# Attention output kept transposed, with sums and rows moved by DMA

### What does this kernel compute?

```python
q = (norm(x) @ Wq + bq).reshape(B, Lq, nh, dh)
k, v = split(source @ Wkv + bkv)            # source: x itself or the context
scores = jnp.einsum('bqhd,bkhd->bhqk', q, k) / jnp.sqrt(jnp.float32(dh))
attn = jax.nn.softmax(scores, axis=-1)      # L3 cross: masked context tokens are left out
out = jnp.einsum('bhqk,bkhd->bqhd', attn, v).reshape(B, Lq, H)
x = x + gate * (out @ Wp + bp)              # cross-attention: no gate
```

### What was edited?

The accumulator's copy stays transposed. SyncE moves its 16 output rows and its 16 rows of sums by eight DMAs per job into two arrays laid out as the projection's left operand; the array of sums reuses the memory of the layer's input. The transpositions, the small reciprocal and the product per job are gone, and so are the second transposition and the value bias in `project_heads`. For heads 0 to 7 VectorE inverts the sums in four pieces of 512 columns, behind four groups of job 19, and Pool multiplies. For heads 8 to 15 VectorE does both, the first half of the tokens at the end of the attention stage and the second in the projection stage. Pool adds the value bias as it spreads each head's values, multiplies weights and bias by the gate, and adds the output bias to x. The projection uses eight PSUM banks in place of four. `TURNS` is reordered.

```diff
-TURNS = {13: "ASSVASSAVSSAVASSAVSSAVASSVASVSSAVASSVASSVASSOVSMASSAVSSAV",
-         16: "SSAVSASSVSAVSSAVSSAVSSAVSSAVSSAVSSASVASVSSASVSAVSSOVSSMASAVSVASSVA"}
+TURNS = {13: "ASSVASVASSSAVASSVASSAVSSAVASSVASSVASSAVSSAVMSSVASASVSSAV",
+         16: "SSAVASSSAVSASVASSVASSVASSVASSVASSVASSVASSVASSVASSVSVSSMAVSSAVSSAV"}
...
-            elif turn == "O":
-                if j:
-                    group("out", j - 1, 0, 1)
...
-    group("out", JOBS - 1, 0, 1)
...
-def attention(nc, g, name, n, out, kvT, xT, ranges, w, bias, brow, group, part, v_all, keep=None, mask_row=None, also=()):
+def attention(nc, g, name, n, oT, sums, o_in, kvT, xT, ranges, w, bias, brow, group, part, v_all, vbias, v_loaded, p_in, pbias, gate=None, keep=None, mask_row=None):
...
-                ("mparts", [P, 2, 2, CH], F16), ("mt", [4 * CH, 2, P], F16), ("o_t", [P, BANK // 2], F32), ("rs", [P, 2, CH * 2], F32),
+                ("mparts", [P, 2, 2, CH], F16), ("mt", [4 * CH, 2, P], F16), ("o_t", [P, 2, 2 * P], F32),
...
+        def out_rows(sp, j):
+
+            h, half = j // 2, j % 2
+            of, to = slice(h % 8 * DH, (h % 8 + 1) * DH), slice(half * QROWS, (half + 1) * QROWS)
+            sp.wait_ge(s.acc_out, j + 1)
+            for dst, at in ((oT, 0), (sums, DH)):
+                for i in range(4):
+                    sp.dma_start(dst[of, h // 8, half * QROWS + i * 2 * P:half * QROWS + (i + 1) * 2 * P],
+                                 b.o_t[32 * i + at:32 * i + at + DH, j % 2, :]).then_inc(o_in[j % 2], 16)
...
-                start_loads(nc, sp, other)
+            start_loads(nc, sp, p_in)
             for j in range(JOBS):
                 max_rows(sp, j)
+                if j >= 2:
+                    out_rows(sp, j - 2)
...
+            for j in range(JOBS - 2, JOBS):
+                out_rows(sp, j)
             sp.wait_ge(s.m_in, 32 * JOBS)
...
             def values(h):
                 if h >= 2:
                     pool.wait_ge(s.pv, NT * 2 * (h - 1))
-                nc.gpsimd.tensor_copy(b.v[:, h % 2, :, 0:DH], v_all[:, h, 0:NT, :]).then_inc(s.v_in, 1)
-                pool.wait_ge(s.v_in, h + 1)
+                o = b.v[:, h % 2, :, 0:DH]
+                nc.gpsimd.tensor_tensor(o, v_all[:, h, 0:NT, :], vbias[:, h * DH:(h + 1) * DH].unsqueeze(1).broadcast_to([P, NT, DH]), ALU.add).then_inc(s.v_in, 1)
+                pool.wait_ge(s.v_in, VSTEPS * h + 1)
+                if keep is not None:
+                    nc.gpsimd.tensor_tensor(o, o, keep[:, 0:NT].unsqueeze(2).broadcast_to([P, NT, DH]), ALU.mult).then_inc(s.v_in, 1)
+                    pool.wait_ge(s.v_in, VSTEPS * h + 2)
 
             for i in range(EARLY, FIRST):
                 split_block(i)
             pool.wait_ge(s.evac, 1 + max(at for at, (kind, _) in enumerate(pieces) if kind == "value"))
+            loaded(pool, v_loaded)
             values(0)
             for i in range(FIRST, 2 * HALF):
                 split_block(i)
-            for h in range(1, NH):
+            values(1)
+            loaded(pool, p_in)
+            if gate is not None:
+                for k in range(KC):
+                    nc.gpsimd.tensor_tensor(w[:, 3, k, :], w[:, 3, k, :], gate[:, :], ALU.mult).then_inc(s.gated, 1)
+                nc.gpsimd.tensor_tensor(pbias[:, :], pbias[:, :], gate[:, :], ALU.mult).then_inc(s.gated, 1)
+                pool.wait_ge(s.gated, KC + 1)
+            for t in range(TT):
+                nc.gpsimd.tensor_tensor(g.x[:, t, :], g.x[:, t, :], pbias[:, :], ALU.add).then_inc(s.biased, 1)
+                pool.wait_ge(s.biased, t + 1)
+            for h in range(2, NH):
                 values(h)
+                if h == 10:
+                    for q in range(4):
+                        of = slice(q * BANK, (q + 1) * BANK)
+                        pool.wait_ge(s.inverse, q + 1)
+                        nc.gpsimd.tensor_tensor(oT[:, 0, of], oT[:, 0, of], sums[:, 0, of], ALU.mult).then_inc(s.scaled, 1)
+                        pool.wait_ge(s.scaled, q + 1)
 
...
-                elif gr.kind == "max":
+                else:
                     pe.wait_ge(s.split, 2 * (gr.job + 1))
                     nc.tensor.transpose(b.ring[0:4 * CH, gr.bank, 0:P // 2].bitcast(F16), b.mparts[:, :, :, :].rearrange("p u i t -> p (u i t)"),
                                         g.ident_h[:, :]).then_inc(s.ring_in, 1)
-                else:
-                    pe.wait_ge(s.acc_out, gr.job + 1)
-                    for c in range(2):
-                        mm = nc.tensor.transpose(b.ring[:, gr.bank, c * P:(c + 1) * P], b.o_t[:, c * P:(c + 1) * P], g.ident[:, :])
-                    mm.then_inc(s.ring_in, 1)
...
             def copy_acc(j):
                 act.wait_ge(s.pv, (j + 1) * NT)
-                if j:
-                    act.wait_ge(s.ring_in, incs_of["out", j - 1])
-                nc.scalar.activation(b.o_t[:, :], b.acc[:, 0:2 * P], ACT.Copy).then_inc(s.acc_out, 1)
+                if j >= 2:
+                    act.wait_ge(o_in[j % 2], OUT * (j // 2))
+                nc.scalar.activation(b.o_t[:, j % 2, :], b.acc[:, 0:2 * P], ACT.Copy).then_inc(s.acc_out, 1)
 
...
-            def normalise(j, bank):
-                h, half = j // 2, j % 2
-                tv = b.ring[:, bank, 0:2 * P].rearrange("p (c i d) -> p c i d", c=2, i=4)
-                rs = b.rs[:, j % 2, :].rearrange("p (c i) -> p c i", c=2)
-                nc.vector.reciprocal(rs, tv[:, :, :, DH]).then_inc(s.rsum, 1)
-                dve.wait_ge(s.rsum, j + 1)
-                o = out[:, 8 * half:8 * (half + 1), h * DH:(h + 1) * DH].rearrange("p (i c) d -> p c i d", i=4)
-                nc.vector.tensor_tensor(o, tv[:, :, :, 0:DH], rs.unsqueeze(3).broadcast_to([P, 2, 4, DH]), ALU.mult).then_inc(s.ring_out, 1)
+            def invert(q):
+
+                if q == 0:
+                    for i in range(2):
+                        dve.wait_ge(o_in[i], OUT * NH // 2)
+                nc.vector.reciprocal(sums[:, 0, q * BANK:(q + 1) * BANK], sums[:, 0, q * BANK:(q + 1) * BANK]).then_inc(s.inverse, 1)
 
             at, of = 3, None
             for gr in groups:
@@ -827,27 +847,32 @@
...
+                else:
                     if gr.job >= 2:
                         dve.wait_ge(s.m_in, 32 * (gr.job - 1))
                     nc.vector.tensor_copy(b.mt[:, gr.job % 2, :], b.ring[0:4 * CH, gr.bank, 0:P // 2].bitcast(F16)).then_inc(s.ring_out, 1)
-                else:
...
+                if gr.kind == "chunk" and gr.job == 19 and gr.at % 4 == 0 and 8 <= gr.at < 24:
+                    invert(gr.at // 4 - 2)
                 if at < 3:
                     split_max(of, at)
                     at += 1
                 if gr.kind == "chunk" and gr.at + gr.count == CHUNKS:
                     at, of = 0, gr.job
-
-
-
-
-def project_heads(nc, g, name, src, vbias, w, biasb, group, next_eps, gate=None, also=()):
-
-    NB, TB = 4, 4
-    jobs = [(q, k) for q in range(TT // 4) for k in range(KC)]
-    with stage(nc, name, ["turned", "out_dve", "out_act", "ready", "gated", "biased", "done"] + STAT_SEMS,
-               [("t", [P, KC, TOK], F32)], [("ps", [P, NB, BANK], F32), ("tp", [P, TB, BANK], F32)]) as (s, b, block):
+            dve.wait_ge(o_in[0], OUT * NH)
+            nc.vector.reciprocal(sums[:, 1, 0:QROWS], sums[:, 1, 0:QROWS]).then_inc(s.inverse, 1)
+            dve.wait_ge(s.inverse, 5)
+            nc.vector.tensor_tensor(oT[:, 1, 0:QROWS], oT[:, 1, 0:QROWS], sums[:, 1, 0:QROWS], ALU.mult).then_inc(s.scaled, 1)
+
+
+
+
+def project_heads(nc, g, name, oT, sums, o_in, w, next_eps, also=()):
+
+    NB = 8
+    OUT = 8 * 16
+    HALFT = TT // 2
+    with stage(nc, name, ["inverse", "scaled", "ready", "done"] + STAT_SEMS, [],
+               [("ps", [P, NB, BANK], F32)]) as (s, b, block):
         @block.sync
         def _(sp):
             for other in also:
@@ -855,19 +880,18 @@
 
         @block.vector
         def _(dve):
-            loaded(dve, group)
-            if gate is not None:
...
+            def scale(q):
+                of = slice(q * BANK, (q + 1) * BANK)
+                nc.vector.reciprocal(sums[:, 1, of], sums[:, 1, of]).then_inc(s.inverse, 1)
+                dve.wait_ge(s.inverse, q - 1)
+                nc.vector.tensor_tensor(oT[:, 1, of], oT[:, 1, of], sums[:, 1, of], ALU.mult).then_inc(s.scaled, 1)
+
             for t in range(TT + 2):
+                if t == 3:
+                    dve.wait_ge(o_in[1], OUT * NH)
+                    scale(2)
+                if t == 5:
+                    scale(3)
                 if t < TT:
                     dve.wait_ge(s.ready, t + 1)
                     nc.vector.tensor_tensor(g.x[:, t, :], g.x[:, t, :], b.ps[:, t % NB, 0:D], ALU.add).then_inc(s.done, 1)
@@ -876,36 +900,17 @@
 
         @block.scalar
         def _(act):
...
             finish_statistics_act(nc, g, act, s)
 
         @block.tensor
         def _(pe):
...
             for t in range(TT):
```

(71 more changed lines are left out.)

### Where does the old version spend its time?

The page is one execution under the profiler, slowest core; times in us unless marked ns, Lnnn a source line. Parts: engine busy times, 40 slices in busy tenths (PEclk is TensorE's granted clock), DMA queues, the critical chain, the costliest instruction groups (busy, mean ns, idle before and its releaser), DMA issues. The chain is left out here.

```text
span 4399.4 us, 84468 instructions
## 1 busy us (share of the span) xinstructions
PE 4086.2 (93%) x32618; PEld 1613.3 (37%) x32618; DVE 3215.2 (73%) x4710; ACT 3078.3 (70%) x5269; POOL 156.8 (4%) x230
## 2 busy tenths in 40 slices
PE   6899998999997999998899998989999988999989
PEld 3232326545563222224333334632222233322246
DVE  5899974432036999996699996169999966998860
ACT  2899992221114999996599996149999965999961
POOL 1000000000002000000100000020000011000000
PEclk9899998999999999999999999989999999999999
DMA  2000001001001000000000001010000000000000
GB/s 64 11 18 17 16 11 39 2 9 48 0 0 22 18 16 15 18 18 9 18 16 15 18 18 36 1 22 18 16 14 18 18 9 19 16 16 16 18 23 20
DMA packets 87673, 78.62 MB, mean 18 GB/s; under 512 B 42514, under 2 KB 75747, under 8 KB 87272
## 3 DMA queue, kind: packets, MB, share of 16 engines
q1 hardware_dynamic: 86312, 72.11, 7.0%
q10 hardware_dynamic: 960, 1.10, 0.2%
HBM read 27.29 MB, written 2.10 MB: 7 GB/s over the span
## 5 line engine op out<-in xcount | busy, mean ns | idle before, releaser
L727 ACT ACTIVATE L2sat_p<-L2sat_s,L2sat_alpha 128x512 f32<-128x512 f32 x1024 | 613.1, 691 | 19.7 <-PE L2sat_s L641 19.5
L727 ACT ACTIVATE L3sat_p<-L3sat_s,L3sat_alpha 128x512 f32<-128x512 f32 x1024 | 613.1, 691 | 19.7 <-PE L3sat_s L641 19.5
L829 DVE TENSOR_REDUCE L3sat_mx<-L3sat_ring 128x2 f32<-128x1024 f32 x512 | 591.9, 1218 | 33.8 <-PE L3sat_ring L621 29.2
L829 DVE TENSOR_REDUCE L2sat_mx<-L2sat_ring 128x2 f32<-128x1024 f32 x512 | 591.8, 1218 | 33.7 <-PE L2sat_ring L621 29.1
L727 ACT ACTIVATE L3cat_p<-L3cat_s,L3cat_alpha 128x512 f32<-128x512 f32 (+1 forms) x832 | 507.4, 690 | 39.4 <-PE L3cat_s L641 35.9
L727 ACT ACTIVATE L0at_p<-L0at_s,L0at_alpha 128x512 f32<-128x512 f32 (+1 forms) x832 | 507.6, 690 | 38.5 <-PE L0at_s L641 35.1
L829 DVE TENSOR_REDUCE L3cat_mx<-L3cat_ring 128x2 f32<-128x802 f32 x512 | 481.2, 987 | 66.1 <-PE L3cat_ring L621 54.6
L727 ACT ACTIVATE L2cat_p<-L2cat_s,L2cat_alpha 128x512 f32<-128x512 f32 (+1 forms) x832 | 507.0, 690 | 32.1 <-PE L2cat_s L641 28.5
L829 DVE TENSOR_REDUCE L0at_mx<-L0at_ring 128x2 f32<-128x802 f32 x512 | 481.3, 987 | 65.1 <-PE L0at_ring L621 53.7
L829 DVE TENSOR_REDUCE L2cat_mx<-L2cat_ring 128x2 f32<-128x802 f32 x512 | 481.5, 987 | 58.5 <-PE L2cat_ring L621 46.6
L652 PE MATMUL L3sat_acc<-L3sat_p,L3sat_v 128*32 128x256 f32 x4096 | 328.0, 392 | 2.0 <-ACT L3sat_p L727 1.8
(11 more groups left out here) (509 smaller groups left out, 4921.8 us busy)
## 6 DMA issues: line engine op xcount, KB each, us to landing
L2sat_k<-L2s_part SPq DMA_DIRECT2D x93, 64.0 KB, 2.3
L3sat_k<-L3s_part SPq DMA_DIRECT2D x93, 64.0 KB, 2.3
L0at_k<-L_part SPq DMA_DIRECT2D x93, 50.0 KB, 2.2
L2cat_k<-L2c_part SPq DMA_DIRECT2D x93, 50.0 KB, 2.2
L3cat_k<-L3c_part SPq DMA_DIRECT2D x93, 50.0 KB, 2.2
L_w<-in_L_xcond_e_w SPq DMA_DIRECT2D x3, 1536.0 KB, 11.7
L0at_q<-L_part SPq DMA_DIRECT2D x189, 16.0 KB, 1.8
L2sat_q<-L2s_part SPq DMA_DIRECT2D x189, 16.0 KB, 1.8
```

Source lines behind the costliest of these rows:

```text
L727: nc.scalar.activation(b.p[0:rows, tile_at % PB, u, :], b.s[0:rows, unit % 3, :], ACT.Exp, scale=b.alpha[0:rows, 2:3]).then_inc(s.probs, 1)
L829: nc.vector.tensor_reduce(b.mx[:, gr.job % 2, gr.at:gr.at + gr.count], b.ring[:, gr.bank:gr.bank + gr.count, 0:WIDE], AX.X, ALU.max).then_ ...
```

### What were the times without the change?

| what | value |
|---|---|
| median of 3 runs | 4405.34 us (4404.16 to 4405.45) |
| the profiled execution's own time | 4401.15 us |
| its span in the trace | 4399.4 us |
| granted TensorE clock, mean over the span | 0.972 |
| PE busy | 4086.2 us (93%) |
| DVE (VectorE) busy | 3215.2 us (73%) |
| ACT (ScalarE) busy | 3078.3 us (70%) |
| POOL (GpSimd) busy | 156.8 us (4%) |

### What did the forecast say?

The prediction took self-attention to be bound by three engines full at once, with more to win in cross-attention. From 4405 us, -79 (jobs), +49 (reciprocals) and +7 (stage ends) gave -23 us: 4382 us, range 4338 to 4416.

### What happened to the run time?

New time over old: 1.0888, so slower.

The changed kernel takes 4797.33 us (4789.9 to 4800.22), the kernel before 4405.3 us: a ratio of 1.0888, 95% interval 1.0869 to 1.0907, or 392 us more. The prediction was 4382 us with a range of 4338 to 4416.

The account below looks back on a forecast made before the run.

Parts of the forecast that it names:

- SyncE's load: All attention jobs: SyncE's load, about 12 of 17 to 20 us per job, was taken to cost no time.
- The saving per job: Output transposes, small reciprocal and product removed: 0.35 us per self-attention job, 0.6 us per cross-attention job, 79 us in all.
- The bound of 17 us per self-attention stage: Self-attention: ScalarE waits only 17.3 us for scores, so TensorE savings can return no more than about 17 us per stage.
- The four long reciprocals: Inside each attention stage: 2.9 us each, charged 2.2 us in cross-attention and 2.7 us in self-attention, 49 us in all.
- the forecast's other case: Whole kernel: credit halves to 40 us, twenty reciprocals stall the ring fully, 58 us; about 4430 us; slower given 0.16.
- The end of a stage: Last accumulator copy to statistics' end: issues and reciprocals in, transposes and bias addition out, about +1.5 us per stage, 7 in all.
- the forecast of 23 us less: Whole kernel: sum of -79, +49 and +7 us, giving 4382 us; faster by over 0.2% given 0.66.

### Why was the prediction wrong?

**The step that failed: that SyncE's load, about 12 of 17 to 20 us per job, lies beside the path.** It does not, and this is the whole loss. SyncE issues one DMA after another, about 0.63 us from start to start. Eight new ones per job stood ahead of the eighteen that load the next head's keys and queries. TensorE starts that head's maxima about half a job after that job's maxima are sent and needs twelve of the loads; in the cross-attention stages it already waited for them before the change. In one job of L2 self-attention, for instance, it was ready for them at 1933.1 us, 10.3 us after SyncE turned to the new issues at 1922.8 us. The twelve loads alone take about 8.7 us to land (11 x 0.63 us until the last is issued, 1.8 us more until it lands), but 5.1 us of new issues came first, and the wait was 3.6 us. Over the five stages it waited 347.8 us, against 45.9 us, and the mean granted clock fell from 0.972 to 0.911. With every transfer kept and only the places in SyncE's queue changed, so that the sixteen for two jobs are issued in the one of them without loads, the kernel took 4401.18 us in place of 4797.33. With only the four issues of the sums moved behind the loads it took 4604.82 us; with all eight behind them 4537.55 us, as the next maxima's two issues were then late in the cross-attention stages. Eight copies that nobody reads, added at the same place to the kernel before, took it from 4413 to 4715.64 us, though they held the queue for only 3.7 us per job. The prediction compared a sum of issue times with a job's length; what counts is when the twelfth load is issued against when it is needed. The queue misses its deadlines at a mean load of about 24 us (2 x 1.4 for the maxima, 16 x 0.63 for the row transfers, 18 x 0.63 for the loads) in two cross-attention jobs of about 33 us.

The page "DMA: Bandwidth & Descriptors" of the Trainium skill, section "Rules for kernel authors", says that spreading DMAs over SP, ACT and GpSimd brings no bandwidth and only saves sequencer issue time. Here issue time was the scarce thing: the packets of the queue that carries these transfers took 8.5% of the DMA engines' time, and the order of issues set the end. A kernel with the transfers on another engine's queue was not tried, so no run here shows what that would save.

**The half clock was not in the sum.** A job with a load took about 6.1 us longer in L2 self-attention than the 19.17 us of its neighbours, though TensorE's wait in it was only 4.0 us (56.4 us in 14 waits). The other 2 us go with the stretch behind a wait in which the granted clock is 0.50. Over the whole kernel, putting the transfers in the job without loads took away 293 us of these waits (347.8 to 54.4 us) and 396 us of time, while the mean granted clock rose from 0.911 to 0.951. No run changed the clock alone, but in the kernel before with the eight added copies one wait of 2.15 us was followed by 16 us at 0.50 without another gap, and that job took 29.1 us in place of 19.9. Why the low clock lasted 6 us behind one wait and 16 behind another was not examined.

**The saving per job: right in kind, too small.** For the transpositions and the small reciprocal and product that are gone, 0.35 us per job were credited in self-attention and 0.6 us in cross-attention. Jobs without a load went from 19.90 to 19.17 us and from 16.34 to 15.64 us, so 0.73 and 0.70 us; what the new order of turns gave of it was not set apart. The bound of 17 us per self-attention stage, read from ScalarE's waits, did not hold: in 31 jobs 0.73 us give 23 us. With the transfers in the jobs without loads ScalarE was busy 605.7 us with its 1024 exponentials there against 613.1 us before, though the mean of one rose from 691 to 708 ns; why was not examined.

**The four long reciprocals: right in kind, under-sized.** The reciprocals of 128x512 that VectorE does inside each attention stage were estimated at 2.9 us each, of which 2.2 or 2.7 us were charged, so 9 to 11 us per stage. They take 3.33 us, and in VectorE's timeline of the changed kernel two groups of maxima and one reciprocal alternate with no gap:

```profile
1873.16 3.33 DVE L839 RECIPROCAL L2s_xT<-L2s_xT 128x512 f32<-128x512 f32 x1
1876.42 2.27 DVE L849 TENSOR_REDUCE L2sat_mx<-L2sat_ring 128x2 f32<-128x1024 f32 x2
1878.62 3.33 DVE L839 RECIPROCAL L2s_xT<-L2s_xT 128x512 f32<-128x512 f32 x1
1881.88 2.27 DVE L849 TENSOR_REDUCE L2sat_mx<-L2sat_ring 128x2 f32<-128x1024 f32 x2
```

All 13.3 us fall between groups of maxima. With the transfers in the jobs without loads, where nothing else disturbs them, the two jobs around them took 52.9 us in L2 self-attention in place of 38.3, so 14.5 us more; in L2 cross-attention they took 45.6 us, 12.8 more than their neighbours. So the ring was held for about their full length, as the forecast's other case had it (58 us in all, at its price of 2.9 us each); no run took them out.

**The end of a stage: mis-sized.** From the last copy of the accumulator to the end of the next norm's statistics, +1.5 us per stage were forecast. It is 31.0 us in place of 23.8 in L2 self-attention. The forecast's terms (4.7 us of issues and two reciprocals with products at 3.6 us come in, the bias addition of 4.42 us and the transpositions go, which took TensorE 3.9 us) already add up to +3.6 us. Measured, the eight issues of the last job hold the stage open for 5 us and VectorE spends 8 us on the reciprocals and products. TensorE also starts the projection at a granted clock of 0.50: its first 32 records take 9.87 us, while 16 later ones take 3.72.

**What is left without the queue.** In the profile of the kernel with the transfers in the jobs without loads, the 31 jobs between the first and the last copy of the accumulator are 29 us shorter than before over the five stages, and the five ends 30 us longer; its span is 7 us longer (4406.5 against 4399.4), so the other 6 us lie outside these stretches. The saving, about 110 us by 0.73 and 0.70 us per job, is spent on the reciprocals (some 67 us, 2 x 14.5 + 3 x 12.8), on slightly longer waits for loads, and on the ends. So even with the queue in order the change is worth nothing that can be measured: the interval of the ratio, 0.9973 to 1.0006, leaves at most 12 us. Against the forecast of 23 us less, the reciprocals cost some 18 us more, the ends 23 and the loads 8, and the jobs saved some 31 more. That adds up to 5 us less, near the 4 measured: even with the queue in order the forecast would have missed by 19 us, and by no more only because its errors partly cancel.

### What carries over to other kernels?

Before transfers are added to a queue, write down for each transfer behind them when it is issued and when it is needed; the queue's mean load, 24 of 33 us here, says nothing about it, and a look at which waits for that queue exist already shows how much room there is. A wait costs more than itself when TensorE comes back at half clock: waits of 4.0 us made jobs 6.1 us longer, and one of 2.15 us made its job 9.2 us longer in the kernel before with eight added copies. Long operations on an engine that feeds a two-sided ring were paid in full here; to place them where that engine idles was not tried.

### What did the runs show of the hardware?

A VectorE reciprocal takes 3.33 us for 128x512 and 6.55 us for 128x1024, 6.3 us per thousand columns, while the product of the same 128x512 takes 0.69 us and of 128x1024 1.23 us. Small ones show the price per column less well: 0.21 us for 8 and 0.25 us for 16 make 5.6 ns per column, against 6.3. A DMA issue on SyncE costs about 0.63 us from start to start, whether it moves 16 KB or 64 KB within SBUF; the added copies of 16 KB of weights to DRAM cost 0.46 us each. TensorE's granted clock fell to 0.50 not only behind waits of 3.6 us but also behind one of 2.15 us, and stayed there for 6 us in the first case and 16 us in the second, with matmuls running without a gap.
